# Flamingo block on eight cores: order of loads, queries and values ahead of layer 0's first heads

**Profile.** One profiled execution on the slowest core, in us unless ns is written; L12 is line 12 of the kernel. 1 busy time (PEld: TensorE's weight loads), 2 busy tenths in 40 slices (PEclk: granted clock), 3 DMA queues, 4 the chain that ended last, 5 costly groups with the idle time before them and its releaser, 6 DMA issues.

```text
span 214.8 us, 4253 instructions; the slowest of 8 cores (210.9 to 214.8 us)
## 1 busy us (share of the span) xinstructions
PE 184.6 (86%) x1620; PEld 152.5 (71%) x1620; DVE 170.9 (80%) x327; ACT 119.4 (56%) x208; POOL 87.5 (41%) x81
## 2 busy tenths in 40 slices
PE   7459899999999999799399988998996768998953
PEld 6127787777777898678388876876885657885951
DVE  3026899889998868896578999997999999585981
ACT  5233889999752579695416655346565434066320
POOL 7018540007578300422037347755377786200120
PEclk9967999999999999999969999999999796999995
DMA  5852979699792726035224422344720000000000
GB/s 146 170 186 58 206 178 209 146 311 355 259 322 122 175 61 157 2 69 129 50 52 98 98 60 64 76 98 101 203 90 5 0 0 3 0 0 3 3 0 24
DMA packets 9092, 23.03 MB, mean 107 GB/s; under 512 B 1776, under 2 KB 2800, under 8 KB 8176
## 3 DMA queue, kind: packets, MB, share of 16 engines
q1 hardware_dynamic: 8640, 22.55, 39.2%
q10 hardware_dynamic: 432, 0.20, 0.3%
HBM read 11.09 MB, written 0.13 MB: 52 GB/s over the span
## 4 chain that ended last, share of the span: by engine, by line
DVE 37%; PE 35%; issue 11%; ACT 8%; DMA 7%; SPq 1%; POOL 0%; DVEq 0%; ACTq 0%
PE ps_o L691 8%; PE ps_t L589 7%; DVE t_probs L1143 6%; DMA t_ctxT<-ctxT_dram 5%; PE ps_j L583 5%; PE ps_s L643 4%; DVE t_k_lo L1234 3%; DVE t_w_pow L1409 3%; DVE t_w_raw L1400 3%; ACT t_q_hi L1054 2%; DMA t_k<-t_k_lo 2%; PE ps_s L845 2%; PE ps_s L722 2%; DVE t_wblk L1253 2%; PE ps_j L572 2%
## 5 line engine op out<-in xcount | busy, mean ns | idle before, releaser
L906 ACT ACTIVATE t_probs<-t_probs,t_negmax 128x1024 f32<-128x1024 f32 x32 | 36.9, 1152 | 6.6 <-DVE t_negmax L1143 6.4
L509 POOL TENSOR_SCALAR t_probs<-t_probs,t_rec 128x1024 f32<-128x1024 f32 x16 | 19.4, 1212 | 49.8 <-DVE t_rec L1151 42.6
L691 PE MATMUL ps_o<-t_pt,t_v 128*64 128x128 f32 (+1 forms) x448 | 26.6, 288 | 6.0 <-issue 5.9
L589 PE MATMUL ps_t<-t_ident,t_probs 128*128 128x128 f32 x216 | 31.1, 284 | 0.8 <-DVE t_pt L1160 0.6
L589 PEld LDWEIGHTS ps_t<-t_ident,t_probs 128*128 128x128 f32 x216 | 26.0, 145 | 5.6 <-DVE t_pt L1160 1.5
L918 ACT ACTIVATE t_pt<-ps_t 128x512 f32<-128x512 f32 x43 | 24.1, 594 | 8.7 <-PE ps_t L589 8.4
L691 PEld LDWEIGHTS ps_o<-t_pt,t_v 128*64 128x64 f32 (+1 forms) x448 | 19.7, 131 | 10.9 <-issue 9.8
L583 PE MATMUL ps_j<-t_wv_hi,t_ctx_hi 128*128 128x256 f32 x60 | 18.9, 316 | 6.9 <-DVE t_k_lo L1234 5.7
L1143 DVE CUSTOM_DVE_ANT_0 t_probs<-ps_s,t_mask_bias 128x1024 f32<-128x1024 f32 x16 | 19.4, 1220 | 2.3 <-PE ps_s L643 2.2
L1143 DVE CUSTOM_DVE_ANT_0 t_probs<-ps_s,t_fside 128x1024 f32<-128x1024 f32 x16 | 19.3, 1212 | 0.0
L1028 ACT ACTIVATE t_v<-ps_j 128x512 f32<-128x512 f32 x15 | 9.0, 597 | 17.9 <-PE ps_j L583 17.9
(11 more groups left out here) (238 smaller groups left out, 426.6 us busy)
## 6 DMA issues: line engine op xcount, KB each, us to landing
t_k<-t_k_hi SPq DMA_DIRECT2D x36, 128.0 KB, 2.4
t_k<-t_k_lo SPq DMA_DIRECT2D x36, 128.0 KB, 2.4
t_w_raw<-w_ff_dram SPq DMA_DIRECT2D x3, 1024.0 KB, 11.1
t_wk<-wk_dram SPq DMA_DIRECT2D x1, 1024.0 KB, 8.4
t_wq<-wq_dram SPq DMA_DIRECT2D x1, 1024.0 KB, 7.8
t_wv<-wv_dram SPq DMA_DIRECT2D x1, 1024.0 KB, 10.9
t_k<-t_k_hi SPq DMA_DIRECT2D x4, 256.0 KB, 3.6
t_k<-t_k_lo SPq DMA_DIRECT2D x4, 256.0 KB, 4.5
```

Source lines behind the costliest of these rows:

```text
L509: pool.tensor_scalar(probs[:, t % NB, :], probs[:, t % NB, :], rec[:, 1, t:t + 1], 0.0, ALU.mult, ALU.add).then_inc(S["l1"]["norm"], 1)
L589: mm = pe.transpose(bank[:, i * P:(i + 1) * P], piece, eye)
L691: mm = pe.matmul(weighed[j * w:(j + 1) * w, :], values, pt[:, g % 2, j, c, :], start=(c == 0), stop=(c == KC - 1), skip_group_check=True)
L906: act.activation(probs[:, t % NB, :], probs[:, t % NB, :], ACT.Exp, scale=-1.0, bias=negmax[:, n, t:t + 1], accum_out=den[:, n, t:t + 1]). ...
```

**Starting point.**

| | us |
|---|---|
| median of 3 runs (lowest, highest) | 215.94 (215.22, 216.27) |
| the three runs | 215.22, 215.94, 216.27 |
| span of the profiled execution, slowest core (2) | 214.8 |
| spans of the eight cores | 210.9 to 214.8 |
| busy in the span: PE, DVE, ACT, POOL | 184.6, 170.9, 119.4, 87.5 |
| share of the chain that ended last: DVE, PE, issue, ACT, DMA | 37%, 35%, 11%, 8%, 7% |

**Reference program.**

```python
def _L0_xattn_ref(query, key, value, mask, wq, bq, wk, bk, wv, bv, wo, bo):
    N_HEADS, KEY_SIZE = 16, 16                      # HIDDEN = 256
    def proj(x, w, b):
        y = jnp.einsum('bsh,oh->bso', x, w) + b
        return y.reshape(B, -1, N_HEADS, KEY_SIZE).transpose(0, 2, 1, 3)
    q, k, v = proj(query, wq, bq), proj(key, wk, bk), proj(value, wv, bv)
    scores = jnp.einsum('bhqd,bhkd->bhqk', q, k) / np.sqrt(KEY_SIZE)
    scores = jnp.where(mask[:, None, :, :], scores, -1000000000.0)
    attn = jax.nn.softmax(scores, axis=-1)
    x = jnp.einsum('bhqk,bhkd->bhqd', attn, v)
    return jnp.einsum('bsh,oh->bso', x.transpose(0, 2, 1, 3).reshape(B, -1, H), wo) + bo
...
x = x + jnp.tanh(g_xattn[0]) * _L0_xattn_ref(_layernorm(x), ctx_1024, ctx_1024, mask_BxSxS2_bf1, ...)
x = x + jnp.tanh(g_ffn[0]) * _L0_ffn_ref(_layernorm(x), ternary_weight, bias, act_scale)
x = x + jnp.tanh(g_xattn[1]) * _L1_xattn_ref(_layernorm(x), ctx_1024, ctx_1024, fside, Wq, Wk, Wv, Wp)
x = x + jnp.tanh(g_ffn[1]) * _L1_ffn_ref(_layernorm(x), gate_w, up_w, down_w, s_in, s_in_down)
```

**Change tried.** In front, the loads are in another order. ScalarE's queue takes the key weights (whole, in one load, behind `x`) and the query weights (behind `ident`). SyncE's queue begins with the context, waits until its second half has landed, and only then issues mask and value weights; `rows` and `w_tern` follow behind the head-pair copies of the first key chunk. On TensorE, `x` is turned ahead of the first keys, the queries are projected between the first keys' two halves with ten small clock matmuls behind them, the turned queries come ahead of the second keys, and both halves of these stand together. The four value projections move behind the transposes of heads 0 and 1, two each. ScalarE, VectorE and GpSimd follow that order; `tanh` of the gates moves to head 6.

```diff
--- before.py
+++ after.py
@@ -88,8 +88,9 @@
 for _i in range(NSUB):
     QUANT[3 + _i].append(_i)
 
-FILL0 = [[("V", 0, 3)]] + [[] for _ in range(HEADS - 1)]
+FILL0 = [[("V", 0, 0), ("V", 0, 1)], [("V", 0, 2), ("V", 0, 3)]] + [[] for _ in range(HEADS - 2)]
 BETWEEN0 = (13, 14, 15)
+TANH0 = 6
 NO_FILL = [[] for _ in range(HEADS)]
 
 MIDST = [[unit for unit in units if unit[0] == "V"] for units in FILL]
@@ -103,7 +104,7 @@
 OWN_BANKS = 1
 
 
-CLOCK = (36, 72, 60, 72)
+CLOCK = (36, 72, 60, 72, 10)
 
 
 def build(nc, x, ctxT, mask, fside, rows, cols, wq0, wk0, wv0, wo0, w_tern, wq1, wk1, wv1, wp1, w_ff, ident, out):
@@ -353,19 +354,18 @@
                 sp.dma_start(T[name][tuple([slice(None)] * len(T[name].shape))], loads[name]).then_inc(LD[name], 16)
 
 
-            sp.dma_start(wk0_sb[:, :, 0:P], wk0[:, :, 0:P]).then_inc(LD["wk0"], 16)
             for c in range(DC):
                 sp.dma_start(ctx[:, c, 0:512], ctxT[:, c, 0:512]).then_inc(LD["ctxT0_%d" % c], 16)
             sp.dma_start(ctx[:, :, 512:SK], ctxT[:, :, 512:SK]).then_inc(LD["ctxT1"], 16)
-            sp.dma_start(wk0_sb[:, :, P:D], wk0[:, :, P:D]).then_inc(LD["wk0"], 16)
-            for name in ("wq0", "wv0", "mask"):
-                load(name)
-            sp.dma_start(T["rows"][:, :], rows.partition_broadcast(P)).then_inc(LD["rows"], 16)
-            for name in ("w_tern",):
+            sp.wait_ge(LD["ctxT1"], 16)
+            for name in ("mask", "wv0"):
                 load(name)
 
             w = 2 * DIM0
             for c in range(DC):
+                if c:
+                    sp.dma_start(T["rows"][:, :], rows.partition_broadcast(P)).then_inc(LD["rows"], 16)
+                    load("w_tern")
                 sp.wait_ge(G["k0hi"], 2 * c + 2)
                 for i in range(P // w):
                     p = c * (P // w) + i
@@ -423,7 +423,7 @@
             def split(i):
                 raw, hi, lo = part_tiles(i)
                 if i < 4:
-                    pool.wait_ge(G["k0"], 2)
+                    pool.wait_ge(G["k0"], PARTS[i][2] + 1)
                 elif i == 4:
                     pool.wait_ge(G["j"], KC // 2)
                     pool.wait_ge(G["q0lo"], 4)
@@ -436,23 +436,22 @@
                 pool.tensor_tensor(lo, raw, hi.bitcast(F32), ALU.subtract).then_inc(G["part"], 1)
 
 
+            split(2)
+            pool.wait_ge(LD["mask"], 16)
+            pool.tensor_scalar(mask_bias[:, :], mask_u8[:, :], -MASKED, MASKED, ALU.mult, ALU.add
+                               ).then_inc(G["maskbias"], 1)
+            split(3)
             pool.wait_ge(LD["wv0"], 16)
             pool.tensor_scalar(wv0_hi[:, :, :], wv0_sb[:, :, :], 1.0, 0.0, ALU.mult, ALU.add).then_inc(G["wv0hi"], 1)
-            for i in (2, 3):
-                split(i)
             pool.wait_ge(G["wv0hi"], 1)
             pool.tensor_tensor(wv0_lo[:, :, :], wv0_sb[:, :, :], wv0_hi[:, :, :].bitcast(F32), ALU.subtract
                                ).then_inc(G["wv0lo"], 1)
 
-            pool.wait_ge(LD["mask"], 16)
-            pool.tensor_scalar(mask_bias[:, :], mask_u8[:, :], -MASKED, MASKED, ALU.mult, ALU.add
-                               ).then_inc(G["maskbias"], 1)
-
 
             low, scaled = slice(P // 2, P), q0_raw[P // 2:P, 0:512]
             pool.wait_ge(LD["cols"], 16)
             pool.wait_ge(G["q0lo"], 2)
-            pool.wait_ge(G["maskbias"], 1)
+            pool.wait_ge(G["wv0lo"], 1)
             for h in range(2):
                 pool.wait_ge(G["q0hi"], 3 + h)
                 if h:
@@ -540,6 +539,7 @@
                 keys = slice(half * 512, (half + 1) * 512)
                 terms = [(w[:, c, :], k[:, c, keys]) for w, k in (
                     (wk0_hi, ctx_hi), (wk0_lo[:, :, P:D], ctx_hi), (wk0_hi, ctx_lo)) for c in range(DC)]
+                pe.wait_ge(G["parthi"], 2 * half + 2)
                 for n, (w, k) in enumerate(terms):
                     if n == 2 * DC:
                         context_split(half)
@@ -714,18 +714,13 @@
                 weigh_values(L, L.groups - 1, range(KC))
 
 
-            def first_keys0():
-                for half in range(2):
-                    keys = slice(half * 512, (half + 1) * 512)
-                    for c in range(DC):
-                        context_loaded(pe, c, half)
-                        mm = pe.matmul(ps_s[:, 0, keys], wk0_sb[:, c, 0:P], ctx[:, c, keys], start=(c == 0),
-                                       stop=(c == DC - 1))
-                    mm.then_inc(G["k0"], 1)
-                    if half == 0:
-                        pe.wait_ge(LD["ident"], 16)
-                        pe.wait_ge(G["xn"], 1)
-                        turn(ps_o, columns(xn), T["ident"][:, :]).then_inc(G["turn_x"], 1)
+            def first_keys0(half):
+                keys = slice(half * 512, (half + 1) * 512)
+                for c in range(DC):
+                    context_loaded(pe, c, half)
+                    mm = pe.matmul(ps_s[:, 0, keys], wk0_sb[:, c, 0:P], ctx[:, c, keys], start=(c == 0),
+                                   stop=(c == DC - 1))
+                mm.then_inc(G["k0"], 1)
 
             def turn_queries0(half):
                 pe.wait_ge(G["q0four"], half + 1)
@@ -738,29 +733,30 @@
                     pe.matmul(bank, clock[:, :], clock[:, :], start=True, stop=True)
             pe.wait_ge(G["clock"], 1)
             raise_clock(CLOCK[0])
+            pe.wait_ge(LD["ident"], 16)
+            pe.wait_ge(G["xn"], 1)
+            turn(ps_o, columns(xn), T["ident"][:, :]).then_inc(G["turn_x"], 1)
             pe.wait_ge(LD["wk0"], 16)
-            first_keys0()
+            first_keys0(0)
 
             pe.wait_ge(LD["wq0"], 16)
             pe.wait_ge(G["xnT"], 1)
             for c in range(DC):
                 mm = pe.matmul(ps_j[:, 0:D], xnT[:, c, :], wq0_sb[:, c, :], start=(c == 0), stop=(c == DC - 1))
             mm.then_inc(G["q0tokens"], 1)
+            raise_clock(CLOCK[4])
+            first_keys0(1)
+            for half in range(2):
+                turn_queries0(half)
             pe.wait_ge(G["wk0part"], 2)
-            second_keys0(0).then_inc(G["k0"], 1)
-            turn_queries0(0)
-            second_keys0(1).then_inc(G["k0"], 1)
-            turn_queries0(1)
-            fill(L0, ("V", 0, 0))
+            for half in range(2):
+                second_keys0(half).then_inc(G["k0"], 1)
             def project_out0(g):
                 pe.wait_ge(S["l0"]["attn"], g + 1)
                 return pe.matmul(ps_j[:, 0:D], attn[:, g, :], wo0_sb[:, g, :], start=(g == 0),
                                  stop=(g == L0.groups - 1))
 
-            def meanwhile0(t):
-                if t < 2:
-                    fill(L0, ("V", 0, t + 1))
-            attention(L0, meanwhile0, FILL0, NO_FILL, lambda t: None)
+            attention(L0, lambda t: None, FILL0, NO_FILL, lambda t: None)
             pe.wait_ge(LD["wo0"], 16)
             for g in range(L0.groups - 1):
                 project_out0(g)
@@ -893,6 +889,7 @@
         @block.scalar
         def _(act):
             act.dma_start(x_sb[:, :], x).then_inc(LD["x"], 16)
+            act.dma_start(wk0_sb[:, :, :], wk0).then_inc(LD["wk0"], 16)
             lns = [0]
 
             def deviation():
@@ -959,36 +956,37 @@
             act.wait_ge(G["warm"], 1)
             load_table(ACT.Sqrt)
             act.dma_start(T["ident"][:, :], ident).then_inc(LD["ident"], 16)
+            act.dma_start(wq0_sb[:, :, :], wq0).then_inc(LD["wq0"], 16)
             act.dma_start(T["cols"][:, :], loads["cols"]).then_inc(LD["cols"], 16)
             deviation()
             load_table(ACT.Exp)
-            for i in range(3):
-                high_part(i)
             act.wait_ge(G["turn_x"], 1)
             act.activation(xnT[:, :, :].rearrange("p c q -> p (c q)"), ps_o[:, 0:D], ACT.Copy
                            ).then_inc(G["xnT"], 1)
+            for i in range(2):
+                high_part(i)
             act.wait_ge(LD["cols"], 16)
             high_keys0(0, 0)
-            high_part(3)
-            high_keys0(0, 1)
             copy_queries0(0)
             copy_queries0(1)
-            act.wait_ge(LD["rows"], 16)
-            act.activation(tg[:, :], tg[:, :], ACT.Tanh).then_inc(G["tanh"], 1)
+            for i in (2, 3):
+                high_part(i)
+            high_keys0(0, 1)
             high_queries0(0)
+            high_queries0(1)
             for half in range(2):
                 high_keys0(1, half)
-            high_queries0(1)
-            take_values0(0)
             exponentials(L0, 0)
-            take_values0(1)
             exponentials(L0, 1)
             for t in range(HEADS):
                 if t + 2 < HEADS:
                     exponentials(L0, t + 2)
-                if t == 0:
-                    take_values0(2)
                 copy_turned(L0, t)
+                for part in ((0, 1), (2,))[t] if t < 2 else ():
+                    take_values0(part)
+                if t == TANH0:
```

(10 more changed lines are left out.)

**After the run.** The kernel now needs 2.8% more time.

| | before | after |
|---|---|---|
| median (lowest, highest), us | 216.0 (215.22, 216.27) | 222.34 (221.59, 223.56) |
| spans of the eight cores, profiled execution, us | 210.9 to 214.8 | 216.3 to 220.3 |

The ratio is 1.0281, 95% interval 1.0244 to 1.0317: 2.8% slower, where the forecast was 213.4 us. Some executions of any of these kernels run a few per cent longer, with a lower clock on one die (four of the chip's eight cores); times and ratios in this document are those of the others.

What follows compares the result with a forecast made beforehand. The prediction took the first 30 us to decide, with TensorE waiting for the context: 4 us gained at the first keys, minus 1.5, some 2.5 us in sum, giving 213.4 us, range 210.9 to 216.4.

Steps and rivals of the forecast that it cites:

- The price of the move: Behind the first transposes: all four value projections instead of one add 4.3 us on busy TensorE, leaving a loss of 1.5 to 2.
- 2 us of earlier transposes: First heads: the first transposes of probabilities were to come about 2 us sooner relative to the keys.
- half a microsecond of slack: TensorE's free time around the first transposes, where it is busy for 7.72 of 8.20 us, set against the added value projections.
- First keys at 13 us: Front: first keys end near 13 us instead of 17.08, 4 us gained, part of it from matmuls at the full clock.
- The context earlier: Early loads: with mask, rows, ternary and value weights removed, the context's second half lands at about 10 us, 3.3 us earlier.
- The VectorE chain: First keys' end to first score maximum: VectorE loses 2.37 us of low context parts; about 1.5 us gained.
- The way to the other side: Front: query weights land last, second-half keys wait and run at 0.50, nothing gained; 217.5 us. Slower in all: 0.13.
- The sum: Whole kernel: 4 minus 1.5, some 2.5 us gained; the rest moves forward as a block.

**Why the prediction was wrong.**

**The main cause: the four value projections were moved from free time of TensorE to a place where it has none.** The change put them, four times 1.43 us, behind the transposes of heads 0 and 1. Before, the first two ran in time in which TensorE would have waited for the low parts of queries and keys, the third between the first scores, and only the last behind the first transposes. With nothing else changed than this move, the kernel took 223.49 us, a ratio of 1.0286, as much as the whole loss of the change (1.0281). From the first transposes to the first group's result (the first attention output that VectorE writes) it took 20.66 us in the changed kernel and 16.20 before; with the values put back alone, 16.20 again. With two of the four put into the hole that they had left, it was 18.05. The copies out of PSUM moved with the projections in all these runs; that TensorE's work is what counts is read from the chain of waits, where all four, 5.98 us, stand one behind the other.

**A second cause: the new front.** It was forecast to gain 4 us and loses by itself: with the values back in their old place the changed kernel still took 219.77 us, 1.0146. The two losses do not simply add, as is said below.

**The price of the move.** The prediction counted 4.3 us of added work rightly, but set 2 us of earlier transposes and half a microsecond of slack against it and made it a loss of 1.5 to 2. Measured: 4.46 us more in that stretch, and transposes only 0.3 us sooner relative to the first keys, so a loss of about 4.2. It also left out that the move makes a hole. TensorE was busy for 0.70 of 3.40 us ahead of head 1's scores, waiting for the low keys, and its granted clock was 0.50 (1.2 GHz) from 25.2 to 30.7 us on the slowest core. Two score matmuls took 1.22 us and eight transposes 1.71, against 0.47 and 0.87 five to six microseconds later in the same trace. With 45 small matmuls of no use in the hole the clock was 1.00, and the first group's result came 1.64 us earlier. The Trainium skill, page "TensorE: Matmul & The Clock Gate", section "What's actually happening", says that "the default state is throttled, and activity releases the throttle"; the trace agrees, with 0.50 behind the hole and 1.00 in the same place with the hole filled. The 45 matmuls did not make the whole kernel faster (222.6 us). On the slowest core of that run what follows the first group's result took 172.7 us instead of 170.1, with a clock of 0.89 instead of 0.94 in a part of layer 1; whether that clock is the reason was not tested.

**First keys at 13 us.** This step failed by most. The prediction took 4 us of gain at the first keys' end. Measured: 16.77 us against 14.58 in the median of the cores, 2.2 us later, and 16.68 on the core with 17.08 before, 0.4 us sooner. It missed two things. The tokens `x` landed after 5.6 us instead of 2.2, once the 256 KB of key weights were issued behind them on the same queue and the context's first load at 0.73 us instead of 1.49, as the landings on core 2 show (first the kernel before, then after):

```profile
t_x<-x_dram ACTq DMA_DIRECT2D x1, 128.0 KB, 2.2
```

```profile
t_x<-x_dram ACTq DMA_DIRECT2D x1, 128.0 KB, 5.6
```

And the change put the turn of the tokens ahead of the first keys in TensorE's program. So the first keys, which don't need the turned tokens, waited 4.3 us on this core for the layer norm of `x`, and 3.1 to 5.0 us on five others for the identity matrix, issued behind the same key weights. They started at 9.5 us instead of 6.4, and the first half of them ran at 0.50. With the values back in their old place, moving the key weights' load from behind `x` to the head of SyncE's queue brought `x` from 6.3 to 3.7 us, the first keys' end from 17.06 to 14.77, and the time from 219.77 to 218.16 us. That edit also delays the context's loads by 0.44 us, so how much of it is the load behind `x` and how much the context beside it stays open. The Trainium skill, page "DMA: Bandwidth & Descriptors", section "Queues, rings and completion order", says that each DMA engine takes turns between the queues it has work for. The trace fits this: `x`, issued first of its queue, was no faster for it once large loads were in flight on both queues.

**The context earlier.** The forecast was that the second half of the context lands 3.3 us earlier, at about 10 us, once mask, rows, ternary and value weights wait. On the slowest core that was right: it was in at 10.08 us, against 13.25. But that core was read as if it stood for all. On three other cores where TensorE waited for this load before (1, 5, 6) it went on at 11.2 to 12.3 us, and in the changed kernel the load was in at 10.3 to 11.5. First keys ended at 17.08 us on the slowest core and at 14.58 in the median of the eight, so there was less to gain on the rest, and with the keys held up by the turn of the tokens even the slowest core had little of it.

**The VectorE chain.** Forecast 1.5 us less from the first keys' end to the first maximum; measured 8.43 instead of 9.35 us on the slowest core, 0.9 less. Right in kind, too large.

**The way to the other side** that the prediction named was that the query weights land last and hold up the second keys. That was not what happened: they took 8.1 us, and TensorE waited for `x` or the identity and not for them. The 217.5 us that it gave would still have been 5 us short.

**The sum.** In the median of the cores: 2.2 us from the later first keys, minus 0.3 up to the first transposes, plus 4.46 from there to the first group's result is 6.35 us, of 6.7 in the span and 6.3 in the time. What follows that result takes 170.3 us, before 169.9. The two causes don't simply add: with the values back in place under the new front 3.2 us of loss are left by the ratio. There the first value projection waits 1.7 us for weights that now come later, and on the five cores whose clock fell behind that wait the first transposes came 1.5 us later than on the three where it stayed at 1.00. With the key weights moved as well, the loss was down to 1.0066; with the key weights moved and the values left where the change put them, it was 1.0153, in a wide interval (1.0061 to 1.0246).

**What stays open.** In the layer behind, the cores of one run differ by up to 4.5 us in what follows the first group's result (167.0 and 171.5 us in the run with two values in the gap), with granted clocks of 1.00 and 0.93 from 110 to 140 us. Over the whole span the mean clocks are 0.956 and 0.942; as an estimate from these, 1.5% of 218 us is 3 of the 4.5. What makes a core fall into such a spell was not tried.

**What to carry to other kernels.**

Before work is moved behind another stage, read how busy its engine is on both sides: where TensorE is busy for 16.29 of 16.30 us, as behind the first heads here, there is nothing to be had, and a hole left behind can cost a second time, by the clock. When an item is put first in an in-order program, all behind it inherit its wait, so ask which loads it hangs on, and what else is issued beside and behind them. Read landmarks on every core, not on the slowest alone, before a gain in the front is summed.

**What was not expected of the hardware.**

A load of 128 KB, issued first on its queue, landed after 5.6 us instead of 2.2 when one of 256 KB was issued behind it on the same queue and the other queue's large loads began at 0.73 us instead of 1.49. It landed after 3.7 us when the 256 KB went over the other queue, ahead of those loads. A wait of 2.8 us on TensorE was followed by 5.5 us at half the clock, in which score matmuls cost 1.22 us a pair instead of 0.47. A wait of 1.7 us, in the changed kernel with the values put back, was followed by a lower clock on five of the eight cores, while on three the clock stayed at 1.00.
